# A two-layer transformer: opening reordered, and the negative maximum in one short chain

### What does this kernel compute?

```python
def layer0(x, c):
    mod = silu(c) @ Wada + bada
    sh_a, sc_a, gt_a, sh_m, sc_m, gt_m = split(mod, 6)
    xm = (layernorm(x) * g1 + be1) * (1 + sc_a) + sh_a
    x = x + gt_a * (causal_attention(xm @ Wqkv) @ Wproj + bproj)
    xm = (layernorm(x) * g2 + be2) * (1 + sc_m) + sh_m
    return x + gt_m * (gelu(xm @ W1 + b1) @ W2 + b2)

def layer1(x, c, key_mask):
    xm = layernorm(x) * (1 + scale1(c)) + shift1(c)
    x = x + masked_attention(xm, key_mask) @ wo.T + bo
    xm = layernorm(x) * (1 + scale2(c)) + shift2(c)
    return x + gelu(xm @ w1.T + b1) @ w2.T + b2
```

### Which lines change?

The q_stack memsets of buffers 0 and 1 are on POOL at the start, that of buffer 2 on POOL after step 0; none is left on DVE. ACT and DVE wait only for the condition vector before they start on the gates. The column and row setup of the tables is done after step 1 instead of in step 2. Of batch 0's restack, the six k transfers are issued by ACT. The mask row is made in attnT, and it and the gates are stored at the start of step 2. x comes in seven pieces instead of four, and the staging of the MLP weights is cut into eight pieces, issued in steps 6 to 13; they are loaded in step 14 instead of 6. The maxima are laid out as the negative maxima are, and the chain (join in layer 0, high part, low part) has one instruction for each link and stands right behind the last head's maximum, ahead of the copy of y.

```diff
--- before.py
+++ after.py
@@ -149,8 +149,8 @@
         xmT = sb("xmT", [P, 2, 2, NF, T], f32r)
         qk_split = sb("qk_split", [P, 2, 2, NF, T], f32r)
         q_split, k_split = qk_split[:, 0], qk_split[:, 1]
-        maxima = sb("maxima", [P, 2, H, 3])
-        negmax = sb("negmax", [P, 2, NT, 2, 2, SLOTS], f32r)
+        maxima = sb("maxima", [P, 2, 3, H])
+        negmax = sb("negmax", [P, 2, NT, 2, H], f32r)
         negmaxT = sb("negmaxT", [32, T], f32r)
         o_sb = sb("o_sb", [P, 2, NG, T])
         rsum = sb("rsum", [P, 2, H])
@@ -165,7 +165,7 @@
         CT = CH // P
         v_flat = v_sb[:].rearrange("p a t h n -> p (a t h n)")
         o_flat = o_sb[:].rearrange("p a g n -> p (a g n)")
-        maskf = negmaxT[0:B]
+        maskf = attnT[0:B, 0, 0]
         xn_flat = xn[:].rearrange("p a t n -> p (a t n)")
         probs_flat = probs[:].rearrange("p a n -> p (a n)")
         free = NF * 6 * D
@@ -217,9 +217,10 @@
         y_bank = [o_bank, s_bank[2]]
 
 
+        cond_loaded = sem("cond_loaded")
         vec_loaded = sem("vec_loaded")
         late_loaded = sem("late_loaded")
-        x_loaded = [sem(f"x_loaded{i}") for i in range(4)]
+        x_loaded = [sem(f"x_loaded{i}") for i in range(7)]
         wa_loaded = sem("wa_loaded")
         wa_high, wa_split = sem("wa_high"), sem("wa_split")
         wm_staged = sem("wm_staged")
@@ -306,8 +307,8 @@
         AHEAD = 2
         ATTN_END, MLP_END = B + 3, NCH
         GATE_AT = ROWS_IN.index("gate_attn") * D
-        VEC_LOADS, LATE_LOADS, STACK_LOADS = 4, 8, 6
-        X_PARTS = (0, 1, 4, 8, B)
+        VEC_LOADS, LATE_LOADS, STACK_LOADS = 3, 8, 6
+        X_PARTS = (0, 1, 4, 8, 10, 12, 14, B)
         EARLY = 2 * D
 
         def tab(layer, kind, f, b):
@@ -338,9 +339,9 @@
                 sp.dma_start(x_sb[:].rearrange("p (t d) -> p t d", d=D)[:, at], xt[:, at, :])\
                     .then_inc(x_loaded[i], 16)
 
-            for dst, src in [(cond, cond_in), (cols[:], cols_in)]:
-                sp.dma_start(dst, src).then_inc(vec_loaded, 16)
+            sp.dma_start(cond, cond_in).then_inc(cond_loaded, 16)
             load_x(0)
+            sp.dma_start(cols[:], cols_in).then_inc(vec_loaded, 16)
             for dst, src in [(ada0[:, :, 0:EARLY], ada0_in[:, :, 0:EARLY]), (ident[:], ident_in)]:
                 sp.dma_start(dst, src).then_inc(vec_loaded, 16)
             sp.dma_start(wa_raw[0], wa_in[0]).then_inc(wa_loaded, 16)
@@ -352,9 +353,16 @@
                              (bias_rows[:, 1], row("bo").to_broadcast((P, D)))]:
                 sp.dma_start(dst, src).then_inc(late_loaded, 16)
 
+            def stage_mlp_weights(layer, which, half):
+
+                dst, src = wm_dram[which][layer], (w1_in, w2_in)[which][layer]
+                n = dst.shape[1] // 2
+                at = slice(half * n, (half + 1) * n)
+                sp.dma_start(dst[:, at], src[:, at]).then_inc(wm_staged, 16)
+
             def load_mlp_weights(layer):
 
-                sp.wait_ge(wm_staged, 32)
+                sp.wait_ge(wm_staged, 16 * 8)
                 for dst, src in ((w1_raw, wm_dram[0]), (w2_raw, wm_dram[1])):
                     sp.dma_start(dst, src[layer]).then_inc(wm_loaded, 16)
 
@@ -419,8 +427,9 @@
                     when(st_ready, g.count(H, H - SBUFS * H))
                     when(q_lo, g.count(1, 1))
                     restack(q_stack, q_split, g, (0, 1, 0), q_stacked)
-                    when(k_lo, g.count(1, 1))
-                    restack(k_stack, k_split, g, (0, 0, 1), k_stacked)
+                    if a.const > 0:
+                        when(k_lo, g.count(1, 1))
+                        restack(k_stack, k_split, g, (0, 0, 1), k_stacked)
                     if layer == 1:
                         at = a.count(1)
                         row = mask_dram[bass.ds(0 if at is None else at, 1), :].unsqueeze(1)\
@@ -431,16 +440,18 @@
             for layer in range(LAYERS):
                 for t in steps(B, AHEAD * layer, 5):
                     if layer == 0 and t.const == 2:
+                        store_tables()
                         load_x(2)
                     if layer == 0 and t.const == 3:
-                        load_x(3)
-                        store_tables()
-                        for dst, src in zip(wm_dram, (w1_in, w2_in)):
-                            sp.dma_start(dst, src).then_inc(wm_staged, 16)
                         sp.wait_ge(mask_stored, 16)
                         sp.wait_ge(gates_stored, 16)
                     step(layer, t)
-                    if layer == 0 and t.const == 6:
+                    if layer == 0 and 4 <= t.const < 8:
+                        load_x(t.const - 1)
+                    if layer == 0 and 6 <= t.const < 14:
+                        i = t.const - 6
+                        stage_mlp_weights(i // 4, i // 2 % 2, i % 2)
+                    if layer == 0 and t.const == 14:
                         load_mlp_weights(0)
                 if layer == 0:
                     sp.wait_ge(y_copied, B)
@@ -642,7 +653,7 @@
                         pe.wait_ge(negmax_ready, gc.count(1, 1))
                         bank = take(layer, t, "negmaxT")
                         for i in range(NT):
-                            src = negmax[:, gc.mod(2), i].bitcast(fp32).rearrange("p a b s -> p (a b s)")
+                            src = negmax[:, gc.mod(2), i].bitcast(fp32).rearrange("p e s -> p (e s)")
                             last = transpose(bank[0:32, i * P:(i + 1) * P], src, ident[:])
                         last.then_inc(negmaxT_ready, 1)
                     for name, first, ready in (("q", 0, q_ready), ("k", D, k_ready)):
@@ -765,13 +776,13 @@
                         pe.wait_ge(setup_done, t.const)
                     if t.const == 2:
                         if layer == 0:
-                            set_up_columns()
                             pe.wait_ge(setup_done, 2)
                         wait(pe, m_ycopied, 2 * NCH * layer or None)
                     if t.const == 3:
                         pe.wait_ge(vones_set, layer + 1)
                     step(layer, t)
-                    if layer == 0 and t.const == 2:
+                    if layer == 0 and t.const == 1:
+                        set_up_columns()
                         set_up_rows()
                 for t in steps(NCH, 1, 2):
                     mlp_step(layer, t)
@@ -780,7 +791,7 @@
         @block.scalar
         def _(act):
             activation = nc.scalar.activation
-            act.wait_ge(vec_loaded, 16 * VEC_LOADS)
+            act.wait_ge(cond_loaded, 16)
             activation(sig, cond, ACT.Exp, scale=-1.0).then_inc(expneg, 1)
             act.wait_ge(setup_done, 1)
             cq = COLS["bqk"][0]
@@ -830,6 +841,15 @@
                         high(q_ready, q_hi, q_stacked, g_bank[1], q_split, 0)
                     if s == SLOT["k"][1] and a.within(B):
                         high(k_ready, k_hi, k_stacked, g_bank[0], k_split, NF)
+                    if s == SLOT["k"][1] and a.within(B) and a.const == 0:
+                        act.wait_ge(k_lo, ga.count(1, 1))
+                        for half in (0, 1):
+                            for row, e in enumerate((0, 0, 1)):
+                                p = HALF * half + HD * row
+                                act.dma_start(k_stack[p:p + HD, ga.mod(SBUFS)].bitcast(fp32)
+                                              .rearrange("d (i f) n -> d i (f n)", f=NF),
+                                              k_split[64 * half:64 * half + 64, e].bitcast(fp32)
+                                              .rearrange("p f n -> p (f n)")).then_inc(k_stacked, 16)
                     if s == SLOT["v"][1] and a.within(B):
                         act.wait_ge(v_ready, ga.count(1, 1))
                         wait(act, pv_done, ga.count(NG, NG - VBUFS * NG))
@@ -961,13 +981,13 @@
 
             def set_up_first():
 
-                dve.wait_ge(vec_loaded, 16 * VEC_LOADS)
                 dve.wait_ge(expneg, 1)
                 link(v.tensor_scalar(sig, sig, 1.0, None, ALU.add))
                 link(v.reciprocal(sig, sig))
                 v.tensor_tensor(silu, sig, cond, ALU.mult).then_inc(silu_ready, 1)
                 row_statistics(0, Step(0))
                 row_normalise(0, Step(0))
+                dve.wait_ge(vec_loaded, 16 * VEC_LOADS)
                 dve.wait_ge(mods_ready, 1)
                 layer0_columns(0, g_bank[0], 0).then_inc(setup_done, 1)
 
@@ -1044,7 +1064,7 @@
             def row_statistics(layer, n):
                 gn = in_layer(layer, n)
                 if layer == 0:
-                    part = max(i for i in range(4) if X_PARTS[i] <= n.const)
+                    part = max(i for i in range(7) if X_PARTS[i] <= n.const)
                     dve.wait_ge(x_loaded[part], 16)
                 if layer:
                     dve.wait_ge(m_added, n.count(1, 1))
@@ -1069,13 +1089,17 @@
```

(57 more changed lines are left out.)

### What does the profiler show before the change?

How to read it: one execution, slowest core, us unless ns; L and a number is a source line. 1 busy time by engine, 2 the same in 40 slices (tenths; PEclk the granted TensorE clock), 3 DMA queues, 4 the chain that set the end, 5 groups by cost and what they waited for, 6 DMA issues and landing times.

```text
span 1241.5 us, 24238 instructions
## 1 busy us (share of the span) xinstructions
PE 1108.3 (89%) x9228; PEld 967.8 (78%) x9228; DVE 805.9 (65%) x1757; ACT 624.7 (50%) x1255; POOL 245.1 (20%) x250
## 2 busy tenths in 40 slices
PE   3849999899899879999996699999999986999998
PEld 2748888788788657799886588787888764898897
DVE  6536666667666646765763678887888755656653
ACT  1216556556555464342442467777677666433431
POOL 2101111211211124323332111111111103112111
PEclk9769999999999999999998799999999989999999
DMA  5894485356446101000018636465555500001001
GB/s 176 129 257 69 63 156 77 59 79 87 61 70 89 18 9 52 9 10 14 13 36 163 92 54 96 64 90 69 84 75 79 80 3 1 18 18 35 18 18 34
DMA packets 49723, 81.50 MB, mean 66 GB/s; under 512 B 8772, under 2 KB 23332, under 8 KB 48452
## 3 DMA queue, kind: packets, MB, share of 16 engines
q1 hardware_dynamic: 49608, 79.95, 37.2%
HBM read 22.64 MB, written 8.44 MB: 25 GB/s over the span
## 4 chain that ended last, share of the span: by engine, by line
PE 64%; DMA 11%; SPq 9%; DVE 7%; issue 5%; ACT 2%; POOL 1%; POOLq 0%; ACTq 0%; DVEq 0%
PE st_bank L530 13%; PE g_bank L530 10%; SPq L398 9%; PE o_bank L530 7%; PE s_bank L530 6%; PE o_bank L618 6%; DMA k_stack<-qk_split 6%; PE s_bank L579 3%; DMA k_stack<-mask_dram 3%; PE s_bank L585 2%; PE st_bank L598 2%; PE st_bank L600 2%; PE st_bank L604 2%; PE s_bank L581 2%; DVE negmax L1131 2%
## 5 line engine op out<-in xcount | busy, mean ns | idle before, releaser
L796 ACT ACTIVATE probs<-st_bank 128x384 f32<-128x384 f32 (+1 forms) x512 | 276.1, 546 | 165.6 <-PE st_bank L600 94.3
L530 PE MATMUL st_bank<-qk_split,q_stack 128*128 128x512 f32 x768 | 188.7, 404 | 15.6 <-ACT probs L890 11.0
L890 ACT ACTIVATE probs<-st_bank,cols 128x512 f32<-128x512 f32 x128 | 88.0, 689 | 219.4 <-PE st_bank L530 192.9
L1077 DVE TENSOR_REDUCE maxima<-s_bank 128x2 f32<-128x512 f32 x256 | 167.5, 682 | 39.5 <-PE s_bank L585 39.4
L530 PEld LDWEIGHTS st_bank<-qk_split,q_stack 128*128 128x128 f32 x768 | 145.6, 192 | 53.8 <-ACT probs L890 14.4
L1073 DVE TENSOR_REDUCE maxima<-s_bank 128x3 f32<-128x384 f32 x256 | 135.6, 550 | 65.7 <-PE s_bank L581 62.6
L585 PE MATMUL s_bank<-k_stack,q_stack 97*128 97x256 f32 x512 | 118.2, 314 | 27.7 <-DMA k_stack<-qk_split 13.5
L530 PE MATMUL g_bank<-xmT,wa 128*128 128x256 f32 x768 | 128.0, 308 | 8.6 <-POOL xmT L1258 4.7
L618 PE MATMUL o_bank<-probs,v_sb 128*32 128x256 f32 (+1 forms) x2048 | 128.4, 370 | 1.6 <-ACT probs L796 1.6
L585 PEld LDWEIGHTS s_bank<-k_stack,q_stack 97*128 97x128 f32 x512 | 80.2, 196 | 56.4 <-issue 43.5
L530 PEld LDWEIGHTS g_bank<-xmT,wa 128*128 128x128 f32 x768 | 109.9, 208 | 10.0 <-issue 5.6
(11 more groups left out here) (114 smaller groups left out, 2186.6 us busy)
## 6 DMA issues: line engine op xcount, KB each, us to landing
q_stack<-qk_split SPq DMA_DIRECT2D x192, 128.0 KB, 4.5
k_stack<-qk_split SPq DMA_DIRECT2D x192, 128.0 KB, 6.3
gate_rows<-gate_dram SPq DMA_DIRECT2D x32, 128.0 KB, 3.0
wm_f32r<-w_dram SPq DMA_DIRECT2D x4, 1024.0 KB, 10.6
out<-x_sb SPq DMA_DIRECT2D x8, 512.0 KB, 2.9
x_sb<-x_in SPq DMA_DIRECT2D x1, 2048.0 KB, 13.6
q_stack<-q_stack SPq DMA_DIRECT2D x4, 384.0 KB
o_sb<-wa_in SPq DMA_DIRECT2D x1, 1024.0 KB, 6.8
```

The lines of the kernel that those rows point to most:

```text
L530: last = mm(dst, weights[i], rows[j], start=(f == 0 and n == 0), stop=(f == tiles - 1 and n == len(TERMS) - 1))
L796: activation(probs[:, h % 8, 0:n], st_bank[h % 2][:, 0:n], ACT.Exp, scale=SCALE)\
L890: activation(h_full[:, m % 2], st_bank[m % 2][:, :], ACT.Gelu, bias=cols[:, cb + m:cb + m + 1])\
L1077: v.reduce_max(maxima[:, gb.mod(2), s, 0:2], bank[:].rearrange("p (i n) -> p i n", n=T), AX.X).then_inc(max_done, 1)
```

### How long did it take before?

| | before |
|---|---|
| median of 3 runs | 1240.45 us (1238.41 to 1245.59) |
| the profiled execution | 1243.25 us, span 1241.5 us |
| busy: PE, weight loads | 1108.3 us (89%), 967.8 us (78%) |
| busy: DVE, ACT, POOL | 805.9 us (65%), 624.7 us (50%), 245.1 us (20%) |
| PE busy from 0 to 46 us | 19.43 us |
| PE busy from 46 to 110 us | 46.55 us, granted clock 0.86 and then 0.76 |
| PE busy from 110 to 400 us (most of layer 0's attention) | 269.34 us of 290 |

### What was expected?

Bounds: the opening's chain of setup and transfers, then in layer 0 TensorE, stopping at the negative maxima's transpose. Gains 6 + 11 + 22 = 39 us from 1240.5 gave about 1201 us, between 1187 and 1219.

### Did it help?

Run time went down by 4.1%.

| | before | changed |
|---|---|---|
| median of the timed executions | 1243.02 us (4 runs, 1238.41 to 1245.99) | 1192.22 us (4 runs, 1188.98 to 1194.03) |
| ratio | | 0.9592, 95% interval 0.9563 to 0.9622 |
| the profiled execution: span, mean granted clock | 1241.5 us, 0.959 | 1186.9 us, 0.974 |

The profiled execution of the changed kernel is its fastest, 3 us under its median, so a difference of 3 us between two profiles says little here.

A forecast was written before the change was run, and what follows sets the result against it.

The forecast's parts named there:

- 6 us from the memsets: Opening: memsets go to POOL or later, gates start about 8 us earlier, some given back; 6 us kept.
- 11 us from the mask and the staging: Opening: mask store off the chain, staging out of the first maximum's way; 11 us counted of 18.7.
- 22 us from the chain of the negative maxima: Layer 0's steps: three DVE operations ahead of the y copy, not seven; 22 us of TensorE's 28.1 us waits go.
- The k transfers on ACT: Opening: ACT issues six k transfers before copying v, TensorE waits for that bank; part of what reduces 8 to 6 us.
- layer 1 would gain little: Layer 1: little gain expected, no size given.
- The rival, staging pieces delaying the restacks of layer 0: Eight layer 0 steps: restacks delayed past the scores, 56 us paid against 39 gained, 1257 us; slower given 0.02.

### Why was the prediction right in direction and range, and which of its terms was off?

The forecast was 1201 us as the sum of three gains, 6 us from the memsets, 11 us from the mask and the staging, 22 us from the chain of the negative maxima; measured were 1192.2 us. The main cause of the gain is the chain of the negative maxima: with the new opening kept and the old seven operations put back in their old place the kernel took 1230.5 us, with the seven operations ahead of the copy of y 1192.5 us on the same chip. That is 38.0 us for the chain and, against 1244.6 us of the kernel before, 14.1 us for the whole opening.

- **The chain was counted 22 us and measured 38 us. This is the step that failed, and it is a matter of size.** The mechanism held: the links stood beside two POOL operations of 1.3 us each, which the copy of y releases, and DVE's links waited them out, the high part 1.34 us and the low part 1.45 us. Ahead of the copy the same operations took 0.26 and 0.40 us. The forecast took 6 us off TensorE's 28.1 us of waits for others that would appear behind them in these steps; none of that size did, and the wait for the maxima went to 0.7 us. Over layer 0's batches 1 to 15 the changed kernel takes 296.8 us from maximum to maximum and the one with the old chain 330.3 us: 33.5 us. Of these 24.1 us are time in which TensorE stood still (25.7 us against 1.6). The forecast also left out what the stops did to the clock. In the changed kernel the granted clock was full (2.4 GHz) in all of these 14 steps; with the old chain it fell in seven of them, and each step's duration times one minus its mean granted clock (as a share of full speed) adds up to 8.1 us, an estimate of what that cost. Together that is 32.2 of the 33.5 us. In the kernel before, too, four steps took 24.8 to 24.9 us where most took 23.4, and in each of the four the clock fell behind the stop. In one of them TensorE stopped for 1.79 us, and its granted clock fell from full to a mean of 0.56, mostly the lower of its two levels, 1.2 GHz. The windows of the kernel before around that stop (stretch and its length in us; busy time of PE, PEld, DVE, ACT, POOL; granted clock; DMA share; GB/s):

```profile
120.00:123.00 3.00, 3.00 (x30) 3.00 (x28) 2.20 (x4) 1.20 (x3) 1.65 (x2) 1.00 0.03 6
123.00:126.00 3.00, 1.21 (x9) 1.01 (x8) 2.87 (x8) 0.86 (x2) 1.63 (x2) 0.87 0.00 0
126.00:129.00 3.00, 3.00 (x27) 2.12 (x26) 1.16 (x2) 1.09 (x2) 0.00 (x0) 0.56 0.10 29
```

  Not every stop does it: other steps of the kernel before, with stops of 1.79 us as well, kept the full clock, and what decides it is not shown here. Where the stops were short, in the kernel with three operations behind the copy of y (0.2 to 0.5 us in 12 of the 14 steps), the clock stayed full in all 14. From 110 to 433 us the kernel before has TensorE busy for 296.97 of 323 us at clock 0.97, the changed one from 88 to 381 us for 291.38 of 293 us at 1.00. About 5 us of the 38 fall behind layer 0's last maximum, most of them in layer 1.

- **What in the chain did it, its place or its length?** Either alone gives most of it, so the two gains do not add. With three operations behind the copy of y the kernel took 1204.5 us: the high part still waits for POOL's first operation, but the single low part starts 0.01 us before the second. That is 26.0 us of the 38, got by shortening alone. With seven operations ahead of the copy it is all 38.0 us, and the three operations there bring nothing more that the timed runs show. The Trainium skill, on the page "SBUF — State Buffer", section "Who interferes with whom", says that DVE and GpSimd share a port pair which one of them holds for a whole instruction while the other blocks, and that it bears on tensor_scalar and on instructions with two inputs in SBUF. The trace agrees: 0.18 us of work took 1.28 us and ended as POOL's 1.28 us did.

- **The memsets off DVE, counted about 8 us, of which 6 kept: the first half was right, the second not.** The gates' matmuls started at 8.51 us instead of 16.71. But the first scores started at 44.10 us instead of 45.49, so 1.4 us were left there, not 6. ACT issued six k transfers from 24.45 to 28.35 us before its copy of v, TensorE waited 4.7 us for the bank, its 48 setup matmuls then took 10.05 us at a granted clock of 0.50, and the row setup of 3.4 us stood ahead of the scores too. The lead only came back later, 8.9 us at the first maximum and 18.0 at the second.

- **11 us for the mask and the staging.** The two together with the rest bring the opening to 14.1 us (95% interval of the ratio 0.9854 to 0.9913, so 11 to 18 us), where 17 were forecast. How they share it is not settled. With staging put back into step 3 the first maximum takes 8.96 us to land and the kernel 1197.3 us, about 3 us more, not clear of the noise; with the mask store put back behind a load of 2 MB it takes 7.67 us to land and ACT waits, but the kernel took 1194.2 us, no difference that can be told. In both traces the second maximum is 3 to 8 us late; what the whole kernel pays of it is not settled. So the mask store's 7.70 us and the first maximum's 11.01 us on the chain of before are not what their removal gives back.

- **The k transfers on ACT, mentioned and priced within the 6 us, cost far more.** With them back on SyncE's queue the kernel took 1180.8 us, 11.8 us less than the kernel with seven operations ahead of the copy of y on the same chip, which took the changed kernel's time. Between the two profiles 7.1 us of it lie ahead of layer 0's last maximum and 4.7 us behind. The first scores started at 36.87 us instead of 44.10: TensorE no longer waited for v, and the 48 setup matmuls took 7.27 us at a mean clock of about 0.7 instead of 10.05 at 0.50. And the forecast missed that the condition, batch number 0 of the layer, holds in layer 1 as well: there ACT issued from 607.70 to 611.59 us, TensorE waited 4.8 us for v, the next batch's restack started later and was waited for 11.1 us, where it is 5.7 us without. That is the larger part of the drop of the lead from 52.1 to 46.1 us between the layers: from layer 0's last maximum to layer 1's first it took 263.0 us before, 269.0 in the changed kernel and 264.7 with the transfers back on SyncE's queue. That layer 1 would gain little held by accident: all that lies behind layer 0's last maximum brought 2.5 us, a loss beside a gain. The Trainium skill's page "DMA: Bandwidth & Descriptors", section "Issuing engines are not separate DMA queues", says that starting transfers from several engines saves only the sequencer's time. The traces agree: with the six on ACT's queue the last one of the first batch landed at 37.01 us (8.4 us in the median from issue to landing), with the same six on SyncE's queue at 36.74 us (7.1 us), and ACT paid 3.9 us of issuing for them.

- **The rival, staging pieces delaying the restacks of layer 0, did not come.** From batch 3's maximum to batch 11's, where the pieces were issued, the changed kernel took 21.4 to 21.9 us for each batch, and the one with all of the staging in step 3 the same; TensorE waited for no restack there. Over layer 0's steps the share of the DMA engines rose from 0.51 to 0.65 and stayed off the path.

### What carries over to other kernels?

When a short chain of DVE operations decides when TensorE goes on, look at what POOL runs beside it: move the chain ahead of the operation that releases POOL before shortening it, and if it can't be moved, cut each link to one instruction that fits between POOL's. A stop of TensorE costs more than its length where the granted clock falls behind it, so count the steps' whole durations and not only the waits. Before transfers are given to a second engine's queue, look at what stands behind them in that engine's own order, and in which layers the condition holds.

### What did the runs show of the hardware that was not expected?

- A DVE operation of 0.19 us that starts 0.01 us before a POOL operation of 1.33 us is not held up; four operations in its place, beside POOL's 1.26 us, took 1.45 us. Which of the two it is was decided by a few hundredths of a microsecond, the same way in every step of a kernel, and the two kernels are 26.0 us apart.
- One stop of TensorE of 1.79 us was followed by a granted clock of 0.56 over 3 us, and four of 14 steps of the kernel before were about 1.45 us longer; other steps, with stops of that size too, kept the full clock.
- The same 48 setup matmuls took 10.05 us at a granted clock of 0.50 behind a wait of 4.7 us, and 7.27 us at a mean of about 0.7 without it.
- Issuing one of the restack transfers takes ACT's queue 0.57 to 0.69 us, about as long as SyncE's (0.55 to 0.61 us for the same six), and ACT's copy of v started only behind the sixth.
